# Longer table loads of tile destinations into registers in a two-layer graph network kernel

## What was changed

In the first layer `bases` is called once for four groups (16 numbers) on SyncE and on VectorE, and the registers are kept between the calls. In the second layer `LD` is 26 in place of 13: one call for a half pass.

```diff
-LD = HC
+LD = SC
+BG = 4
...
+            sp_at = {}
+
             def windows(k, g):
-                at = bases(mybir.EngineType.SP, k * GT, GT)
+                if k % BG == 0:
+                    sp_at[0] = bases(mybir.EngineType.SP, k * GT, min(BG * GT, TILES - k * GT))
                 after(sp, x_mm, k - GROUPS + 1)
                 for j in range(GT):
-                    sp.dma_start(Pwin[:, g * GT + j, :], p_tab[ds(at[j], 128), :]).then_inc(win_in[g], 16)
+                    sp.dma_start(Pwin[:, g * GT + j, :], p_tab[ds(sp_at[0][k % BG * GT + j], 128), :]).then_inc(win_in[g], 16)
...
                     if j == 0:
-                        at[0] = bases(mybir.EngineType.DVE, k * GT, GT)
+                        if k % BG == 0:
+                            at[0] = bases(mybir.EngineType.DVE, k * GT, min(BG * GT, TILES - k * GT))
                         dve.wait_ge(o_mm, k + 1)
-                    win = accT[:, ds(at[0][j], 128)]
+                    win = accT[:, ds(at[0][k % BG * GT + j], 128)]
```

## What the kernel has to compute

```python
def layer0(x, src, dst):                       # edge convolution, maximum
    h = x @ W1 + b1
    e = concatenate([h[dst], h[src] - h[dst]], axis=-1)
    m = relu(relu(e @ W2 + b2) @ W3 + b3)
    return relu(segment_max(m, dst, num_segments=N))

def layer1(x, src, dst):                       # attention, sum
    logit = leaky_relu((x @ we_dst)[dst] + (x @ we_src)[src] + be, 0.01)
    ev = exp(logit - segment_max(logit, dst)[dst])
    a = ev / segment_sum(ev, dst)[dst]
    c = segment_sum((x @ w_proj + b_proj)[src] * a[:, None], dst)
    h = relu(relu(concatenate([elu(c), x], axis=1) @ w1 + b1) @ w2 + b2)
    return gamma * (h - mean(h, axis=0)) / sqrt(var(h, axis=0) + EPS) + beta

x = layernorm(x + layer0(x, src, dst))
x = layernorm(x + layer1(x, src, dst))
```

## Baseline

| | before |
|---|---|
| median of 3 runs | 5477.12 us |
| the profiled execution's own time | 5484.18 us |
| its span | 5482.4 us |
| mean granted TensorE clock in it | 0.719 of full speed |
| PE (TensorE) busy | 3429.8 us, 63% |
| POOL (GpSimd) busy | 3105.5 us, 57% |
| DVE (VectorE) busy | 2530.7 us, 46% |
| ACT (ScalarE) busy | 1563.8 us, 29% |
| chain that ended last | PE 41%, "issue" 23%, another core or an unknown queue 17%, DVE 11% |

### Its profile

How to read it: one execution, slowest core, us unless ns; L and a number is a source line. 1 busy time by engine, 2 the same in 40 slices (tenths; PEclk the granted TensorE clock), 3 DMA queues, 4 the chain that set the end, 5 groups by cost and what they waited for, 6 DMA issues and landing times.

```text
span 5482.4 us, 63087 instructions
## 1 busy us (share of the span) xinstructions
PE 3429.8 (63%) x18152; PEld 2646.5 (48%) x18152; DVE 2530.7 (46%) x7849; ACT 1563.8 (29%) x2320; POOL 3105.5 (57%) x3270
## 2 busy tenths in 40 slices
PE   3788888888788788887444545455454554454456
PEld 2666666666666666664233334333333333333332
DVE  2354444544445444457444434344443444444445
ACT  1344444444444444444211212111121211111113
POOL 5666666666666666662555555555555555555530
PEclk6899999999999999998555555555555555555556
DMA  6444444444444444441222222222222222222210
GB/s 146 127 144 139 127 138 125 142 130 135 131 137 137 129 133 130 138 128 65 61 60 58 65 55 65 58 60 62 62 65 55 66 60 59 60 60 57 68 27 24
DMA packets 406962, 505.61 MB, mean 92 GB/s; under 512 B 101210, under 2 KB 327444, under 8 KB 406622
## 3 DMA queue, kind: packets, MB, share of 16 engines
q1 hardware_dynamic: 292446, 281.83, 16.2%
q0 software_dynamic: 105056, 217.07, 16.0%
q10 hardware_dynamic: 9122, 2.75, 0.3%
HBM read 485.61 MB, written 15.68 MB: 91 GB/s over the span
## 4 chain that ended last, share of the span: by engine, by line
PE 41%; issue 23%; another core or an unknown queue 17%; DVE 11%; ACT 4%; DVEq 1%; DMA 1%; ACTq 1%; SPq 0%
PE bank L860 7%; PE bank L740 7%; PE bank L741 7%; PE bank L765 7%; PE bank L748 7%; DVE Z L1137 6%; PE bank L756 3%; DVE Z L1129 3%; ACT Z L544 1%; ACT Z L539 1%; ACT Z L551 1%; PE bank L821 1%; ACT Z L600 1%; DVEq L253 1%
## 5 line engine op out<-in xcount | busy, mean ns | idle before, releaser
L450 POOL DMA_INDIRECT G<-x_tab,srcT x1612 | 1530.6, 950 | 1181.8 <-PE bank L860 629.0
L450 POOL DMA_INDIRECT G<-q_tab,srcT x1612 | 1525.2, 946 | 915.4 <-remote 445.1
L860 PE MATMUL bank<-Z,G 128*128 128x128 f32 x3224 | 1008.3, 461 | 446.9 <-DVE Z L1129 315.9
L860 PEld LDWEIGHTS bank<-Z,G 128*128 128x128 f32 x3224 | 751.0, 299 | 689.1 <-DVE Z L1129 471.3
L1002 DVE TENSOR_TENSOR accT<-accT,bank 128x128 f32 x1612 | 454.2, 282 | 1169.7 <-remote 828.1
L740 PE MATMUL bank<-ident,G 128*128 128x128 f32 x3224 | 702.7, 297 | 197.1 <-issue 139.0
L1137 DVE SCALAR_TENSOR_TENSOR Z<-Z,evr,bank 128x128 f32 x1612 | 552.8, 343 | 568.0 <-remote 340.9
L1129 DVE TENSOR_SCALAR Z<-iota,relT,evr 128x128 f32<-128x128 f32 x1612 | 607.0, 383 | 428.1 <-issue 271.3
L741 PE MATMUL bank<-Z 128*128 128x128 f32 x3224 | 704.8, 297 | 92.7 <-issue 86.8
L740 PEld LDWEIGHTS bank<-ident,G 128*128 128x128 f32 x3224 | 544.6, 208 | 259.1 <-issue 257.2
L741 PEld LDWEIGHTS bank<-Z 128*128 128x128 f32 x3224 | 549.8, 210 | 108.3 <-issue 108.0
(11 more groups left out here) (188 smaller groups left out, 2515.8 us busy)
## 6 DMA issues: line engine op xcount, KB each, us to landing
Z<-p_tab SPq DMA_DIRECT2D x1612, 64.0 KB
Z<-meta SPq DMA_DIRECT2D x62, 896.0 KB
Z<-meta SPq DMA_DIRECT2D x62, 832.0 KB
Z<-meta SPq DMA_DIRECT2D x62, 768.0 KB
G<-q_tab,srcT POOLq DMA_INDIRECT x1612
G<-x_tab,srcT POOLq DMA_INDIRECT x1612
x_tab<-X SPq DMA_DIRECT2D x13, 264.0 KB, 2.1
q_tab<-Z SPq DMA_DIRECT2D x13, 256.0 KB, 3.2
```

The source lines that it names most:

```text
L450: return pool.indirect_dma_start(to, None, of, bass.IndirectOffsetOnAxis(ap=srcT[:, t:t + 1], axis=0))
L860: nc.tensor.matmul(bank[t % 4][:, 0:128], G[:, t % PASS, 1:F + 1], EW[t % 4], start=True, stop=True).then_inc(t_mm, 1)
```

## Expected

The prediction took no engine as full and the second layer as bound by a chain of waits with VectorE and TensorE in turns. 5477 - 70 (second layer) - 10 (first layer) = 5397, so 5400 us, range 5335 to 5475.

## On the chip

Change in run time: +5.0%.

| | before | after |
|---|---|---|
| median | 5471.36 us (5459.45 to 5507.58, 10 runs) | 5748.76 us (5742.32 to 5756.23, 10 runs) |
| ratio, 95% interval | | 1.0496, 1.0473 to 1.0519 |
| profiled execution: time and span | 5484.18 us, 5482.4 us | 5753.06 us, 5751.3 us |
| register loads of VectorE in the trace | 527 | 163 |

A forecast was written before the change was run, and what follows sets the result against it.

The forecast's parts named there:

- 62 loads of 3.0 us go, 70 us of that are won: Second layer: 62 of 124 loads go, 186 us at 3.0 us each, 112 us after longer loads, 70 us counted.
- The cost of a longer load: Second layer: 13 more numbers in a load cost 1.2 us, estimated from the shortest load, leaving 112 us.
- The small share of the first layer (10 us won): First layer, loads on VectorE and SyncE: 10 us won, as a 16-number load delays a scan once in four groups.
- The way to the other side that was named: Second layer: cost proportional to numbers, longer head load delays sums and gathers; 1 us each half pass, 5540 us; slower 0.06.

## Review

### Why the prediction missed

The forecast was 5400 us (5335 to 5475), faster; measured were 5749 us, slower. In the second layer GpSimd gathers rows for 26 tiles at a time, one gather in 1.25 us; the first 13 are released by the 13th sum of an earlier half pass, the other 13 by its 26th, and gathers that follow each other without a wait are called a burst. The softmax of a half pass runs beside such a burst.

**What made the kernel slower by 5%** is the second layer alone: with the first layer's half of the change alone the ratio was 1.0009. There a half pass of 26 tiles grew from 43.6 to 47.9 us, 61 times, 267 us. Two causes are shown, the share of each in part by subtraction. (1) The one load at the head of a half pass takes 3.95 us on average where the first of two took 2.02 us, and lies in the loop that sets the pace: end of a burst of gathers, end of the softmax, load, 13 sums, release of the next burst. That is 61 x 1.9 = 118 us, and with loads made 2.09 us shorter the full change gained 134 us. (2) The load in the middle is gone, so the 26th sum comes before the 13th gather of the running burst is done; the gathers no longer pause, and run on through the whole softmax. There TensorE's signals come late: the four instructions of a softmax that wait for a matmul start 3.9, 8.5, 6.6 and 4.2 us on average after its record ends, and the softmax takes 23.3 us instead of 11.7. The remaining 267 - 118 = 149 us are put down to this by subtraction; it is what is left of 11.6 us more in each softmax when the missing load and sums that are no longer late are set against it. With a pause put back by a wait of GpSimd, and all loads as changed, the softmax took 5.5 us and the kernel 1.6% over the kernel before on the same chip; without the second layer's gathers the softmax took 4.3 us. The granted clock is not the cause: in the second layer it is 0.54 before and 0.52 after, and 0.56 in the run with all loads short, which lost 7.3%.

**"62 loads of 3.0 us go, 70 us of that are won": this step failed.** The load in the middle was in the chain of waits, with 0.46 us and the 2.54 us behind it, and the chain was read as a price list. (It also holds less than was counted: 75 of the second layer's 124 loads, with 32 us of their own and not 55.) But GpSimd was at that moment busy with 13 gathers of 1.25 us, 16.3 us in all, and some 10 us into a burst TensorE's signals become late. The load pushed the last sums into that stretch: the 26th addition began 18.6 us after the burst's first gather in the half passes with a pause, and 9.5 us after it in the changed kernel. So the sums did end earlier, by more than the load's length, but nothing of that was won: the next softmax then ran inside the burst and ended only 4.7 us after its last gather (4.3 to 6.8 us). With both loads of a half pass made short in the otherwise unchanged kernel (1.10 us for 2.95), 7.3% was lost, and the 26th addition began at 14.2 us.

**The cost of a longer load** was put at 1.2 us for 13 more numbers, from the shortest load. It is 0.97 us (2.07 - 1.10) only where the load starts at a multiple of four numbers, and 2.87 us (5.82 - 2.95) elsewhere. The rows held both: gaps of 0.31 and 2.16 us behind the same instruction; both were named, and the short one was taken as the measure. The Trainium skill ("Runtime: NRT & Kernel Launch", section "Instruction fetch mechanics") gives some 200 ns for each register even in bulk, on a page that speaks of loads from HBM. The loads here come from SBUF, and their long level, 5.82 us / 26 = 0.22 us, agrees, while the short one, 2.07 us / 26 = 0.08 us, does not.

**The small share of the first layer (10 us won)** was mis-sized but harmless: no difference was measured. A load of 16 numbers takes 1.10 us against 0.34 us for 4, so three of four loads are saved with 0.26 us for each group of four, and VectorE waits for TensorE there anyway.

**The way to the other side that was named** (a load costs in proportion to its numbers, so nothing is won, and the head of the half pass gets longer) was the right loop with the wrong amount: a longer load at the head delays the first sums and the release of the gathers. It was priced at 1 us for a half pass and 5540 us, with a chance of 0.06 for anything slower by over 1%; the longer load at the head alone measures 1.9 us, and the loss of the pause, which was not foreseen, is larger by the subtraction above. GpSimd's waits on the sums, 579 us in 57 pieces between 2700 and 5200 us before, one for each half pass, were seen and not followed: each is the wait for the 13th sum, which what is done ahead of the sums delays.

### What to carry to other kernels

Before taking a wait out of the chain of waits, ask what is released at its end and what runs beside it: here a load of 3 us in the middle of 26 sums helped to make a pause in the gathers, and where it was cut short along with the load at the head, the kernel lost 7.3%. Work at the head of this loop, ahead of the release of the next gathers, is paid in full (134 us for 61 x 2.09 us); a scan of 2.36 us put behind the release into the changed kernel cost nothing that can be seen (2.2% over the kernel before, against 5.0% and 9.6% without it on other chips). When one long load replaces two, look at where each starts, and at the loads one by one: here a median hid two levels with a factor of 2.8 between them.

### What the runs showed of the hardware

- In these traces a register load of VectorE from an SBUF row takes 0.34 us for 4 numbers, 1.10 us for 13 or 16, 1.86 us for 28 and 2.07 us for 26 where it starts at a multiple of 16 bytes, and 2.95 us for 13 and 5.82 us for 26 elsewhere. 28 numbers are thus faster than 26 even from such a start, and reading 28 from a multiple of four costs 1.86 us where 26 from elsewhere cost 5.82. (The Trainium skill, "DMA: Bandwidth & Descriptors", section "Latency and other measured facts", gives `tensor_load` a floor of some 600 ns; the 0.34 us measured here lies below it.)
- While GpSimd's indirect gathers run without a pause, signals from TensorE to VectorE and ScalarE come late, by amounts some 0.7 us apart (6.45, 7.12, 7.81 and 8.47 us for the scan) and up to 15.5 us for one step in the kernel after. A signal of VectorE in the same stretch does not: its difference of 4065.62 is over at 4065.90, and ScalarE's exponential starts at 4065.94. It sets in some 10 us into a burst: in the kernel before, a burst begins at 3996.69, the sums keep their pace of 0.64 us until 4006 but for the load in the middle, and then wait:

```profile
4008.82 0.35 DVE L1137 SCALAR_TENSOR_TENSOR Z<-Z,evr,bank 128x128 f32 x1 [2.11 <-PE bank L860]
4011.00 0.35 DVE L1137 SCALAR_TENSOR_TENSOR Z<-Z,evr,bank 128x128 f32 x1 [1.83 <-remote]
4014.49 0.35 DVE L1137 SCALAR_TENSOR_TENSOR Z<-Z,evr,bank 128x128 f32 x1 [3.15 <-remote]
```

  A pause of 2.65 us in the gathers ends it. What in the gathers does this, and whether the matmuls or only their signals are late, stays open; no run here took the two apart. Transfers of instructions are too few to be behind each late signal: between 2700 and 5300 us the kernel after has 97 packets of them for 54 half passes, with up to four late signals in each.
- This loop has more than one course, and which it takes hangs on a few us: the same second layer ran with 28 of 62 softmaxes quick (under 6 us) on one chip and 58 of 62 on another, 43.6 and 40.8 us for a half pass, while the full change had none in between and cost 5.0% on the one and 9.6% on the other.
